# Gradient pass of a group-norm layer: one quotient computed from other operands, its additions and product shared between VectorE and GpSimd, one PSUM copy on ScalarE

## The chip, the cores and the metric

The kernel runs on one core of a Trainium2 chip. The metric is the device time of one execution in microseconds (us). Before the change three runs took 13412.26, 13426.72 and 13433.42 us; their median is 13426.72 us.

## The reference, cut to what matters

The program has a first layer (two blocks of convolution, attention and a gated unit on images of 2x64x256x256) and a second layer, which trains a small modifier for two steps and then applies it. The change lies in the gradient of that second layer:

```python
h = einsum('bchw,oc->bohw', x, w1);  group norm of h;  h = gn(h) * gn_w + gn_b
y = einsum('bohw,co->bchw', gelu(h), w2) + x
loss = mean((mean(y) - running_mean)**2) + mean((var(y) / (running_var + 1e-8) - 1)**2)
# two steps: gradient of the loss for w1, gn_w, gn_b, w2, momentum, new parameters
```

The gradient passes through gelu(z) = z * Phi(z), whose derivative is Phi(z) + z * density(z). The kernel has g = gelu(z) from ScalarE's table and needs Phi(z) = g / z.

## The kernel before, in words

`layer1` runs, for each of its two training steps, a forward pass over the image and then `backward`. `backward` works on units of two image rows (512 columns; with the two row parities a hidden tile is 128x1024 fp32). A strip has 4 units of each of two images, 8 units in all (`BODY`), and there are 16 strips, so 128 units a pass and 256 in both. Buffers go round in rings of 4 (`RING`).

There is no planner: each engine has its own written queue, made by calling its `step` for every index i. A step handles unit u in front and the unit v = u - 3 (`LAG`) at the back. Engines are tied together by counting semaphores alone.

- TensorE, a step in order: `ps_d` = w2 gradient product of unit v (L2403), turns of both halves of `g` of v (L2389), hidden product of u (L2222), turns of `ys` of v and `xs` of u, turns of both halves of `dh` of v (waiting until ScalarE has copied the turned `ys` and `xs` out of the two PSUM slots), output product of u (L2436), then the 16 accumulating products into `ps_e` of v (L2447, L2448), which wait for the copies of both turned halves of `dh`.
- ScalarE, a step in order: wait for the last products into `ps_e`, copies of the two turned halves of `g` (`gt`, L2457), `g` = Gelu, copy `yt`, copy `xt` (L2462), `z` = Identity (L2472), copy of the second turned half of `dh` (`dt`, L2457), `zz` = Square, `den` = `zz` + 1e-30 (L2495). In odd steps it then computes exp for two units (L2500). Gelu and Exp need a table load each, so there are two loads in two steps.
- VectorE, a step in order: `dh` (L2548) of v, `ys` (L2557) of u - 1, the sum of `ps_e` once in 4 units (L2565), reciprocal of the first half of `den` (L2568), copy of the first turned half of `dh` (`dt`, L2572), reciprocal of the second half (L2575), and the distribution value (`gz` + tiny) * `den` (L2578), where `gz` = g * z.
- GpSimd, a step in order: for unit u - 2 the tail z = density * z (L2513) and the derivative gz + z (L2517); for unit u `xb` (L2525) and gz = g * z (L2529).
- SyncE loads a strip of `xs` (L2382) after its last unit has been read by GpSimd and TensorE; the strip is needed again 4 units later.

"Odd" and "even" below are the parity of the step index; the exps stand at the end of odd steps.

Of the kernel before, what the change touches and what calls it, by code (L numbers as in the profile page):

```python
# [15 lines left out]
P = 128  # L16
# [15 lines left out]
TINY = 1e-30  # L32
# [6 lines left out]
ALU = mybir.AluOpType  # L39
# [4 lines left out]
def constants():  # L44

    p = np.arange(P)
    eye = np.eye(P)
    half = (p[:, None] // 64 == p[None, :] // 64)
    col = np.arange(512)
    parts = {  # L50
        "ident": eye,
        "ident2": np.vstack([np.eye(64)] * 2),
        "center": eye - half / 64.0,
        "mean": half / 64.0,
        "halves": (p[:, None] // 64 == np.arange(2)[None, :]) / 64.0,
        "pairmean": np.vstack([np.eye(64)] * 2) / 64.0,
        "group": (p[:, None] // GROUP == p[None, :] // GROUP) * 1.0,

        "vmask": (col[None, :64] % 16 // 8 == p[:, None] // 64) * 1.0,

        "kmask": (p[:, None] // 16 % 4 == np.arange(4)[None, :]) * 1.0,
        "lower": -1.0 * (p[:, None] % 16 == 8),
        "iota": np.tile(np.arange(64.0), (P, 1)),
        "pair": np.tile(np.eye(64), (2, 2)),
        "eps": np.full((P, 1), LN_EPS),
        "tiny": np.full((P, 1), TINY),
        "log_peak": np.full((P, 1), np.log(INV_SQRT_2PI)),

    }
    at, n = {}, 0  # L70
    for name, a in parts.items():
        at[name] = (n, n + a.shape[1])
        n += a.shape[1]
    return np.ascontiguousarray(np.hstack(list(parts.values())).astype(np.float32)), at
# [1667 lines left out]
def layer1(nc, I, sem, sbt, pst, clear, c, IMG, STAT, out):  # L1742
# [29 lines left out]
    acc = sbt(ctx, "acc", [P, N, P + 1])  # L1772
    m_loaded, m_link = sem("m_loaded"), sem("m_link")
    S = {k: sem("m_" + k) for k in """in_loaded0 in_loaded1 out_stored0 out_stored1 turned copied gram_done summed
        h_done gelu_ready z_ready zz_ready den_ready gz_ready density_ready tail_ready inverse_ready phi_ready
        xb_free xb_ready dgelu_ready y_done y_ready stats_ready d_done dh_ready ef_done out_ready
        turned_x turned_y turned_g0 turned_g1 turned_d0 turned_d1
        copied_x copied_y copied_g0 copied_g1 copied_d0 copied_d1""".split()}
# [542 lines left out]
def backward(nc, sbt, pst, clear, c, S, allsems, x_in, prm, w1t, w2n, sc, bi, ab, dhs, acct):  # L2321
# [4 lines left out]

    names = """h_done gelu_ready z_ready zz_ready den_ready gz_ready density_ready tail_ready inverse_ready phi_ready
        dgelu_ready y_done xb_ready y_ready d_done dh_ready ef_done summed  # L2330
        turned_x turned_y turned_g0 turned_g1 turned_d0 turned_d1
        copied_x copied_y copied_g0 copied_g1 copied_d0 copied_d1""".split()
# [1 line left out]
    RING, LAG = 4, 3  # L2334
# [18 lines left out]
    with ExitStack() as ctx:  # L2353
# [19 lines left out]
        with nc.Block() as block:  # L2373
# [79 lines left out]
            @block.scalar  # L2453
            def _(act):
                def copy_hidden(v, dst, slot, name):
                    act.wait_ge(S["turned_" + name], v + DONE)
                    nc.scalar.copy(dst, pt[:, slot, :].rearrange("p (b c) -> p b c", b=4)  # L2457
                                   ).then_inc(S["copied_" + name], 1)

                def copy_channels(v, dst, slot, name):  # L2460
                    act.wait_ge(S["turned_" + name], v + DONE)
                    nc.scalar.copy(dst, pt[:, slot, :].rearrange("p (b a c) -> p b a c", b=4, a=2)  # L2462
                                   ).then_inc(S["copied_" + name], 1)

                def step(s, i, real):
                    u = s * BODY + i
                    v = u - LAG
                    n, k = place(i)
                    front, back = real(0), real(LAG)

                    def affine(dst, func, name):
                        nc.scalar.activation(dst[:, i % RING, :, :], ph[:, :, :], func, bias=bi[:, n:n + 1],  # L2472
                                             scale=sc[:, n:n + 1]).then_inc(S[name], 1)

                    if back:
                        act.wait_ge(S["ef_done"], v - 1 + DONE)
                        copy_hidden(v, gt[:, 0, :, :], 0, "g0")
                        copy_hidden(v, gt[:, 1, :, :], 1, "g1")
                    if front:
                        act.wait_ge(S["h_done"], u + DONE)  # L2480
                        act.wait_ge(S["turned_g1"], u - RING + DONE)
                        act.wait_ge(S["dgelu_ready"], u - RING + DONE)
                        affine(g, ACT.Gelu, "gelu_ready")
                    if back:
                        copy_channels(v, yt[:, :, :, :], 0, "y")
                    if front:
                        act.wait_ge(S["ef_done"], u - RING + DONE)
                        copy_channels(u, xt[:, i % RING, :, :, :], 1, "x")
                        affine(z, ACT.Identity, "z_ready")
                    if back:  # L2490
                        copy_hidden(v, dt[:, 1, :, :], 1, "d1")
                    if front:
                        affine(zz, ACT.Square, "zz_ready")
                        act.wait_ge(S["zz_ready"], u + DONE)
                        nc.scalar.activation(den[:, i % RING, :, :], zz[:, i % RING, :, :], ACT.Identity, bias=c("tiny")  # L2495
                                             ).then_inc(S["den_ready"], 1)
                        if i % 2 == 1:
                            act.wait_ge(S["den_ready"], u + DONE)
                            for j in ((i - 1) % RING, i % RING):
                                nc.scalar.activation(zz[:, j, :, :], zz[:, j, :, :], ACT.Exp, bias=c("log_peak"),  # L2500
                                                     scale=-0.5).then_inc(S["density_ready"], 1)

                steps(act, step)

            @block.gpsimd
            def _(pool):
                def step(s, i, real):
                    u = s * BODY + i
                    if real(2):
                        w, r = u - 2, (i - 2) % RING  # L2510
                        pool.wait_ge(S["density_ready"], w + DONE)
                        pool.wait_ge(S["gz_ready"], w + DONE)
                        nc.gpsimd.tensor_tensor(z[:, r, :, :], zz[:, r, :, :], z[:, r, :, :], ALU.mult  # L2513
                                                ).then_inc(S["tail_ready"], 1)
                        pool.wait_ge(S["tail_ready"], w + DONE)
                        pool.wait_ge(S["phi_ready"], w + DONE)
                        nc.gpsimd.tensor_tensor(gz[:, r, :, :], gz[:, r, :, :], z[:, r, :, :], ALU.add  # L2517
                                                ).then_inc(S["dgelu_ready"], 1)
                    if real(0):
                        n, k = place(i)  # L2520
                        if k == 0:
                            pool.wait_ge(S[f"in_loaded{n}"], s * 16 + 16)
                        pool.wait_ge(S["y_ready"], u - 2 + DONE)
                        pool.sem_inc(S["xb_free"], 1)
                        nc.gpsimd.tensor_scalar(as_rows(xb[:, i % 2, :]), rows(xs, n, k), ab[:, 1:2], ab[:, 0:1],  # L2525
                                                ALU.mult, ALU.add).then_inc(S["xb_ready"], 1)
                        pool.wait_ge(S["z_ready"], u + DONE)
                        pool.wait_ge(S["dh_ready"], u - RING + DONE)
                        nc.gpsimd.tensor_tensor(gz[:, i % RING, :, :], g[:, i % RING, :, :], z[:, i % RING, :, :], ALU.mult  # L2529
                                                ).then_inc(S["gz_ready"], 1)  # L2530

                steps(pool, step)

# [1 line left out]
            def _(dve):  # L2535
                def step(s, i, real):
# [27 lines left out]
                        dve.wait_ge(S["summed"], sums - 1 + DONE)  # L2564
                        nc.vector.tensor_tensor(acct[:, n, :], acct[:, n, :], pe_[:, :], ALU.add).then_inc(S["summed"], 1)  # L2565
                    if real(1):
                        dve.wait_ge(S["den_ready"], w + DONE)
                        nc.vector.reciprocal(den[:, r, 0, :], den[:, r, 0, :])  # L2568
                    if real(LAG):
                        dve.wait_ge(S["turned_d0"], v + DONE)  # L2570
                        dve.wait_ge(S["ef_done"], v - 1 + DONE)
                        nc.vector.tensor_copy(dt[:, 0, :, :], pt[:, 0, :].rearrange("p (b c) -> p b c", b=4)  # L2572
                                              ).then_inc(S["copied_d0"], 1)
                    if real(1):
                        nc.vector.reciprocal(den[:, r, 1, :], den[:, r, 1, :]).then_inc(S["inverse_ready"], 1)  # L2575
                        dve.wait_ge(S["inverse_ready"], w + DONE)
                        dve.wait_ge(S["gz_ready"], w + DONE)
                        nc.vector.scalar_tensor_tensor(gz[:, r, :, :], gz[:, r, :, :], TINY / 2, den[:, r, :, :],  # L2578
                                                       ALU.add, ALU.mult).then_inc(S["phi_ready"], 1)

                steps(dve, step)
_INS = ["x"] + [f"L0_conv_{k}" for k in "pos_w pos_b ln1_g ln1_b qkv_w qkv_b lepe_w lepe_b wo_w wo_b ln2_g ln2_b fc1_w fc1_b pw_w dw_w dw_b fc2_w fc2_b".split()] + [
# [27 lines left out]
```

## Time and profile before

| | before |
|---|---|
| median of three runs | 13426.72 us |
| the profiled execution's own time | 13424.91 us |
| its span | 13423.1 us |
| granted TensorE clock, mean | 0.952 |
| busy: TensorE, VectorE, ScalarE, GpSimd | 11985.0, 7809.1, 6245.2, 3397.9 us |

The span is cut into stages that follow one another. The two backward passes are the stretches in which `den` and `gz` are written; they run at about 9820 to 11250 us and 11640 to 13070 us. Busy time is the time in which at least one instruction of the engine runs. A timeline row gives the start in us from the span's start, the duration in us, engine, line, operation and tiles, and in brackets how long the engine was idle before it and what ended the wait.

### The profile page before, as it was taken

How to read it: one execution, taken by the hardware profiler on the slowest of the kernel's cores; microseconds unless marked ns; L12 is line 12 of the kernel's file. 1: busy time of each engine (PE TensorE's matmuls, PEld its weight loads, DVE VectorE, ACT ScalarE, POOL GpSimd, SP SyncE). 2: the span in 40 equal slices, each digit the busy share in tenths (PEclk: the TensorE clock that was granted, in tenths of full speed). 3: DMA queues.
4: the chain of work that ended last, by engine and by line, in shares of the span. 5: the costliest groups of instructions: out<-in, count | busy, mean ns of one | idle time of the engine just before them, and what ended most of it. 6: DMA issues, size and time to landing. Idle time of an engine off the chain costs nothing. (4 is left out here: it accounts for less than half of the span.)

```text
span 13423.1 us, 177177 instructions
## 1 busy us (share of the span) xinstructions
PE 11985.0 (89%) x61006; PEld 6021.4 (45%) x61006; DVE 7809.1 (58%) x9701; ACT 6245.2 (47%) x8062; POOL 3397.9 (25%) x2078
## 2 busy tenths in 40 slices
PE   7989999899899899899998998998878887788878
PEld 4545444445533255455553454335335553255542
DVE  3445555424555544455553255553489997699992
ACT  2435555303422134355551043222478886688875
POOL 2320000000032233100000001321057773277760
PEclk9999999999999899999999999999989998899999
DMA  4542222497733255422226975333310001200006
GB/s 124 168 155 68 75 75 74 116 229 244 256 112 112 78 151 168 128 77 78 75 68 164 228 275 195 112 111 123 109 41 25 24 23 46 76 25 22 25 16 200
DMA packets 999952, 1500.22 MB, mean 112 GB/s; under 512 B 93424, under 2 KB 887088, under 8 KB 897200
## 3 DMA queue, kind: packets, MB, share of 16 engines
q1 hardware_dynamic: 931504, 1428.12, 35.6%
q10 hardware_dynamic: 68096, 67.12, 1.6%
q8 instruction: 256, 4.19, 0.1%
q14 instruction: 96, 0.79, 0.0%
HBM read 839.98 MB, written 655.10 MB: 111 GB/s over the span
## 5 line engine op out<-in xcount | busy, mean ns | idle before, releaser
L1197 DVE TENSOR_REDUCE a_mx<-ps_p 128x8 f32<-128x512 f32 x2048 | 1320.5, 687 | 1329.7 <-PE ps_p L1092 1329.5
L1161 ACT ACTIVATE a_pr<-ps_k 128x1024 f32<-128x1024 f32 x1024 | 1049.4, 1025 | 844.9 <-PE ps_k L1111 844.9
L1355 PE MATMUL ps_l<-l_v,l_band 128*128 128x512 f32 x2560 | 1109.1, 595 | 90.4 <-DMA l_v<-V 89.9
L1092 PE MATMUL ps_p<-a_kb,a_q 64*128 64x256 f32 x8192 | 1081.5, 383 | 89.6 <-issue 71.5
L1111 PE MATMUL ps_k<-a_qm,a_kb 64*128 64x512 f32 x4096 | 1138.8, 633 | 12.5 <-ACT a_pr L1161 12.5
L1092 PEld LDWEIGHTS ps_p<-a_kb,a_q 64*128 64x128 f32 x8192 | 797.1, 190 | 643.5 <-DVE a_mx L1197 311.0
L532 POOL TENSOR_TENSOR g_xd<-g_xs 128x1280 f32<-128x1280 f32 x64 | 149.5, 2337 | 3438.3 <-DMA g_x<-X 3438.3
L1670 ACT ACTIVATE g_ge<-g_xc,dwb 128x1024 f32<-128x1024 f32 x256 | 280.0, 1140 | 1548.4 <-DVE g_xc L1689 1548.3
L2568 DVE RECIPROCAL den<-den 128x512 f32<-128x512 f32 x256 | 854.9, 3339 | 3.0 <-ACT den L2495 3.0
L2575 DVE RECIPROCAL den<-den 128x512 f32<-128x512 f32 x256 | 853.8, 3335 | 0.0
L1508 ACT ACTIVATE x_sq<-ps_c 128x512 f32<-128x512 f32 x256 | 152.9, 597 | 1457.2 <-PE ps_c L1473 1457.2
L1355 PEld LDWEIGHTS ps_l<-l_v,l_band 128*128 128x128 f32 x2560 | 485.1, 190 | 714.5 <-issue 700.0
L2222 PE MATMUL ps_h<-xs,w1t 64*128 64x512 f32 x2560 | 727.0, 651 | 77.6 <-DMA xs<-IMG 72.1
L2513 POOL TENSOR_TENSOR z<-zz,z 128x1024 f32<-128x1024 f32 x256 | 638.7, 2495 | 360.9 <-ACT zz L2500 360.9
L2389 PE MATMUL ps_t<-cst,dh 128*128 128x128 f32 x2048 | 345.0, 321 | 389.2 <-ACT yt L2462 389.2
L2447 PEld LDWEIGHTS ps_e<-dt,xt 128*64 128x64 f32 x4096 | 541.0, 157 | 318.8 <-issue 162.9
L2529 POOL TENSOR_TENSOR gz<-g,z 128x1024 f32<-128x1024 f32 x256 | 604.1, 2360 | 283.7 <-ACT z L2472 283.6
L2447 PE MATMUL ps_e<-dt,xt 128*64 128x128 f32 x4096 | 577.5, 302 | 89.7 <-DVE dt L2572 86.5
L2517 POOL TENSOR_TENSOR gz<-gz,z 128x1024 f32<-128x1024 f32 x256 | 603.0, 2356 | 168.9 <-DVE gz L2578 158.7
L1386 DVE TENSOR_TENSOR l_a<-ps_l,l_a 128x512 f32<-128x512 f32 x256 | 176.9, 691 | 756.7 <-PE ps_l L1355 756.5
L1070 POOL TENSOR_TENSOR a_kb<-keys,cst 128x256 f32<-128x256 f32 x256 | 157.4, 615 | 1784.1 <-PE ps_k L1111 1581.4
L1111 PEld LDWEIGHTS ps_k<-a_qm,a_kb 64*128 64x128 f32 x4096 | 332.0, 186 | 609.9 <-ACT a_pr L1161 495.0
(364 smaller groups left out, 24907.0 us busy)
## 6 DMA issues: line engine op xcount, KB each, us to landing
xs<-IMG SPq DMA_DIRECT2D x192, 1024.0 KB, 4.9
AO<-a_ao SPq DMA_DIRECT2D x128, 1024.0 KB, 7.2
g_xs<-XH SPq DMA_DIRECT2D x64, 1280.0 KB, 6.1
X<-p_x SPq DMA_DIRECT2D x64, 1024.0 KB
XH<-p_xh SPq DMA_DIRECT2D x64, 1024.0 KB, 3.8
V<-p_v SPq DMA_DIRECT2D x64, 1024.0 KB, 3.8
a_xs<-XH SPq DMA_DIRECT2D x64, 1024.0 KB, 9.3
l_v<-V SPq DMA_DIRECT2D x256, 256.0 KB, 11.3
```

The lines of the kernel that those rows point to most:

```text
L1092: mm = nc.tensor.matmul(pp[:, k, t, :], q[rows_of, i % 4, px], kb[rows_of, i % 4, :, :].rearrange("p h k -> p (h k)"), start=True, stop=True)
L1111: mm = nc.tensor.matmul(pk[:, k, :], kb[rows_of, i % 4, 2 * pair:2 * pair + 2, :].rearrange("p h k -> p (h k)"), qm[rows_of, i % 2, WPIX * ...
L1161: nc.scalar.activation(pr[:, h, pair, :, :], pk[:, :, :], ACT.Exp).then_inc(S["probs_ready"], 1)
L1197: ins = nc.vector.reduce_max(mx[:, i % 2, 2 * g:2 * g + 2, 4 * k:4 * k + 4, 8], pp[:, k, :, :].rearrange("p t (h k) -> p t h k", h=4), AX.X)
L1355: mm = nc.tensor.matmul(out, matrix(x), source(x), start=(x == 0), stop=(x == 4))
L2222: mm = nc.tensor.matmul(ph[:, par, :], w1t[hp, :], xs[hp, n, UNIT * k:UNIT * k + UNIT, :], start=True, stop=True)
L2447: nc.tensor.matmul(pe_[0:64, :], xt[:, r, b, par, :], dt[:, par, b, :], **ends)
L2513: nc.gpsimd.tensor_tensor(z[:, r, :, :], zz[:, r, :, :], z[:, r, :, :], ALU.mult).then_inc(S["tail_ready"], 1)
L2517: nc.gpsimd.tensor_tensor(gz[:, r, :, :], gz[:, r, :, :], z[:, r, :, :], ALU.add).then_inc(S["dgelu_ready"], 1)
L2529: nc.gpsimd.tensor_tensor(gz[:, i % RING, :, :], g[:, i % RING, :, :], z[:, i % RING, :, :], ALU.mult).then_inc(S["gz_ready"], 1)
L2568: nc.vector.reciprocal(den[:, r, 0, :], den[:, r, 0, :])
L2575: nc.vector.reciprocal(den[:, r, 1, :], den[:, r, 1, :]).then_inc(S["inverse_ready"], 1)
```

## The change

The distribution value becomes (g + t) / (z + 2t) with t = 1e-30, in place of (g*z + t/2) / (z*z + t).

- ScalarE adds 2t to `z` in place (same line, same size) where it added t to `zz` into `den`. It also copies the first turned half of `dh` (`copy_hidden` with slot 0), just ahead of the second. Its exps no longer wait for the addition.
- VectorE takes the reciprocals of `z` into `den`, adds t to the first half of `g` into `gz` (a tensor_scalar of 128x512 between the two reciprocals), and no longer copies `dh` nor computes the product of 128x1024.
- GpSimd no longer computes g*z for unit u. For unit u - 2 it now adds t to the second half of `g` (tensor_scalar, 128x512) and multiplies by `den` (tensor_tensor, 128x1024), between the tail and the final addition. It waits for both reciprocals before the tail.

```diff
@@ ScalarE @@
                     if back:
+                        copy_hidden(v, dt[:, 0, :, :], 0, "d0")
                         copy_hidden(v, dt[:, 1, :, :], 1, "d1")
                     if front:
                         affine(zz, ACT.Square, "zz_ready")
                         act.wait_ge(S["zz_ready"], u + DONE)
-                        nc.scalar.activation(den[:, i % RING, :, :], zz[:, i % RING, :, :], ACT.Identity, bias=c("tiny")
-                                             ).then_inc(S["den_ready"], 1)
+                        act.wait_ge(S["z_ready"], u + DONE)
+                        nc.scalar.activation(z[:, i % RING, :, :], z[:, i % RING, :, :], ACT.Identity, bias=c("lift")
+                                             ).then_inc(S["lifted"], 1)
                         if i % 2 == 1:
-                            act.wait_ge(S["den_ready"], u + DONE)
                             for j in ((i - 1) % RING, i % RING):
...
@@ GpSimd @@
                         pool.wait_ge(S["density_ready"], w + DONE)
-                        pool.wait_ge(S["gz_ready"], w + DONE)
+                        pool.wait_ge(S["inverse_ready"], w + DONE)
                         nc.gpsimd.tensor_tensor(z[:, r, :, :], zz[:, r, :, :], z[:, r, :, :], ALU.mult
                                                 ).then_inc(S["tail_ready"], 1)
+                        pool.wait_ge(S["gelu_ready"], w + DONE)
+                        pool.wait_ge(S["dh_ready"], w - RING + DONE)
+                        pool.sem_inc(S["xb_free"], 1)
+                        nc.gpsimd.tensor_scalar(gz[:, r, 1, :], g[:, r, 1, :], c("tiny"), None, ALU.add).then_inc(S["gz_ready"], 1)
+                        pool.wait_ge(S["gz_ready"], w + DONE)
+                        nc.gpsimd.tensor_tensor(gz[:, r, :, :], gz[:, r, :, :], den[:, r, :, :], ALU.mult
+                                                ).then_inc(S["phi_ready"], 1)
                         pool.wait_ge(S["tail_ready"], w + DONE)
                         pool.wait_ge(S["phi_ready"], w + DONE)
                         nc.gpsimd.tensor_tensor(gz[:, r, :, :], gz[:, r, :, :], z[:, r, :, :], ALU.add
...
-                        pool.wait_ge(S["z_ready"], u + DONE)
-                        pool.wait_ge(S["dh_ready"], u - RING + DONE)
-                        nc.gpsimd.tensor_tensor(gz[:, i % RING, :, :], g[:, i % RING, :, :], z[:, i % RING, :, :], ALU.mult
-                                                ).then_inc(S["gz_ready"], 1)
@@ VectorE @@
                     if real(1):
-                        dve.wait_ge(S["den_ready"], w + DONE)
-                        nc.vector.reciprocal(den[:, r, 0, :], den[:, r, 0, :])
-                    if real(LAG):
-                        dve.wait_ge(S["turned_d0"], v + DONE)
-                        dve.wait_ge(S["ef_done"], v - 1 + DONE)
-                        nc.vector.tensor_copy(dt[:, 0, :, :], pt[:, 0, :].rearrange("p (b c) -> p b c", b=4)
-                                              ).then_inc(S["copied_d0"], 1)
+                        dve.wait_ge(S["lifted"], w + DONE)
+                        dve.wait_ge(S["phi_ready"], w - RING + DONE)
+                        nc.vector.reciprocal(den[:, r, 0, :], z[:, r, 0, :])
                     if real(1):
-                        nc.vector.reciprocal(den[:, r, 1, :], den[:, r, 1, :]).then_inc(S["inverse_ready"], 1)
-                        dve.wait_ge(S["inverse_ready"], w + DONE)
-                        dve.wait_ge(S["gz_ready"], w + DONE)
-                        nc.vector.scalar_tensor_tensor(gz[:, r, :, :], gz[:, r, :, :], TINY / 2, den[:, r, :, :],
-                                                       ALU.add, ALU.mult).then_inc(S["phi_ready"], 1)
+                        dve.wait_ge(S["gelu_ready"], w + DONE)
+                        dve.wait_ge(S["dh_ready"], w - RING + DONE)
+                        nc.vector.tensor_scalar(gz[:, r, 0, :], g[:, r, 0, :], c("tiny"), None, ALU.add)
+                    if real(1):
+                        nc.vector.reciprocal(den[:, r, 1, :], z[:, r, 1, :]).then_inc(S["inverse_ready"], 1)
```

The rest of the change declares the constant `lift` = 2e-30 and the semaphore `lifted` in place of `den_ready`.

## Rows read from the trace of the kernel before

**Rows 1.** The page: busy time of each engine over the whole span.
```profile
PE 11985.0 (89%) x61006; PEld 6021.4 (45%) x61006; DVE 7809.1 (58%) x9701; ACT 6245.2 (47%) x8062; POOL 3397.9 (25%) x2078
```

**Rows 2.** Windows, backward pass: length, PE, PEld, DVE, ACT, POOL busy, PEclk, DMA.
```profile
9900.00:11100.00 1200.00, 974.33 (x7352) 614.67 (x7352) 1171.42 (x785) 1019.72 (x1191) 858.60 (x434) 0.92 0.07 24
```

**Rows 3.** Tile den, same stretch: min/median/max ns, first and last start.
```profile
L2568 DVE RECIPROCAL den<-den x109: 3334/3340/3344, 9900.0 to 11098.6; 128x512 f32<-128x512 f32 x109
...
L2578 DVE SCALAR_TENSOR_TENSOR gz<-gz,den x108: 1224/1724/2698, 9908.8 to 11095.6; 128x1024 f32<-128x1024 f32 x108
```

**Rows 4.** Windows from one copy yt to the next, three steps in a row.
```profile
10501.72:10512.21 10.49, 9.74 (x68) 6.53 (x68) 10.25 (x9) 7.07 (x10) 8.47 (x6) 0.84 0.00 0
10512.21:10524.02 11.81, 8.40 (x68) 5.06 (x68) 11.78 (x8) 11.72 (x15) 7.39 (x5) 1.00 0.26 89
10524.02:10534.28 10.26, 9.50 (x68) 6.08 (x68) 9.44 (x8) 7.19 (x11) 8.12 (x5) 0.83 0.00 0
```

**Rows 5.** Timeline of ScalarE through the long interval (odd step, exps at its end).
```profile
10512.21 0.57 ACT L2462 COPY yt<-ps_t 128x512 f32<-128x512 f32 x1
...
10514.25 0.60 ACT L2457 COPY dt<-ps_t 128x512 f32<-128x512 f32 x1
10514.72 1.24 ACT L2472 ACTIVATE zz<-ps_h,bi,sc 128x1024 f32<-128x1024 f32 x1
...
10518.46 2.19 ACT L2500 ACTIVATE zz<-zz,cst 128x1024 f32<-128x1024 f32 x2
10520.55 1.05 ACT L2457 COPY gt<-ps_t 128x512 f32<-128x512 f32 x2
10521.62 1.28 ACT L2472 ACT_TABLE_LOAD   x1
10522.91 1.20 ACT L2472 ACTIVATE g<-ps_h,bi,sc 128x1024 f32<-128x1024 f32 x1
10524.02 0.57 ACT L2462 COPY yt<-ps_t 128x512 f32<-128x512 f32 x1
```

**Rows 6.** Timeline of all engines through the first short interval.
```profile
10502.35 1.14 PE L2389 MATMUL ps_t<-cst,dh 128*128 128x128 f32 x8 [2.34 <-ACT yt L2462]
...
10503.04 0.69 DVE L2572 COPY dt<-ps_t 128x512 f32<-128x512 f32 x1 [0.20 <-PE ps_t L2389]
...
10503.76 0.60 ACT L2457 COPY dt<-ps_t 128x512 f32<-128x512 f32 x1
...
10504.71 0.42 PE L2447 MATMUL ps_e<-dt,xt 128*64 128x128 f32 x1
...
10507.85 1.13 PE L2403 MATMUL ps_d<-ys,w2n 64*128 64x512 f32 x4
...
10509.64 1.21 DVE L2548 SCALAR_TENSOR_TENSOR dh<-ps_d,gz 128x1024 f32<-128x1024 f32 x1
10509.66 1.07 ACT L2457 COPY gt<-ps_t 128x512 f32<-128x512 f32 x2 [3.01 <-PE ps_t L2389]
```

**Rows 7.** Timeline: the products into ps_e in the long interval, and what follows.
```profile
10515.66 0.32 PE L2447 MATMUL ps_e<-dt,xt 128*64 128x128 f32 x1 [0.66 <-DVE dt L2572]
...
10517.55 1.13 PE L2403 MATMUL ps_d<-ys,w2n 64*128 64x512 f32 x4
```

**Rows 8.** Timeline of the second short interval: turns of dh, and what follows.
```profile
10524.65 1.97 PE L2389 MATMUL ps_t<-cst,dh 128*128 128x128 f32 x8 [2.34 <-ACT yt L2462]
...
10526.65 0.58 ACT L2457 COPY dt<-ps_t 128x512 f32<-128x512 f32 x1 [0.47 <-PE ps_t L2389]
...
10528.07 0.27 PE L2447 MATMUL ps_e<-dt,xt 128*64 128x128 f32 x1
```

**Rows 9.** Timeline: the tail on GpSimd after the exps, and the next dh.
```profile
10519.68 2.58 POOL L2513 TENSOR_TENSOR z<-zz,z 128x1024 f32<-128x1024 f32 x1 [2.86 <-ACT zz L2500]
...
10519.96 1.22 DVE L2548 SCALAR_TENSOR_TENSOR dh<-ps_d,gz 128x1024 f32<-128x1024 f32 x1
```

**Rows 10.** Groups over the whole span: busy us, mean ns of one, idle before.
```profile
L2578 DVE SCALAR_TENSOR_TENSOR gz<-gz,den 128x1024 f32<-128x1024 f32 x256 | 467.3, 1825 | 8.8
...
L2529 POOL TENSOR_TENSOR gz<-g,z 128x1024 f32<-128x1024 f32 x256 | 604.1, 2360 | 283.7 <-ACT z L2472 283.6
...
L2525 POOL TENSOR_SCALAR xb<-xs,ab 128x512 f32<-128x512 f32 x256 | 197.2, 770 | 963.1 <-DMA xs<-IMG 963.1
...
L2572 DVE COPY dt<-ps_t 128x512 f32<-128x512 f32 x256 | 167.9, 656 | 65.1 <-PE ps_t L2389 62.2
...
L1551 DVE COPY x_wide<-x_rstd 128x512 f32<-128x512 f32 x256 | 109.3, 427 | 26.3
```

More of the change, by code:

```diff
@@ L66, in constants @@
         "tiny": np.full((P, 1), TINY),
+        "lift": np.full((P, 1), 2 * TINY),
         "log_peak": np.full((P, 1), np.log(INV_SQRT_2PI)),
@@ L1774, in layer1 @@
     S = {k: sem("m_" + k) for k in """in_loaded0 in_loaded1 out_stored0 out_stored1 turned copied gram_done summed
-        h_done gelu_ready z_ready zz_ready den_ready gz_ready density_ready tail_ready inverse_ready phi_ready
+        h_done gelu_ready z_ready zz_ready lifted gz_ready density_ready tail_ready inverse_ready phi_ready
         xb_free xb_ready dgelu_ready y_done y_ready stats_ready d_done dh_ready ef_done out_ready
@@ L2321, in backward @@
 def backward(nc, sbt, pst, clear, c, S, allsems, x_in, prm, w1t, w2n, sc, bi, ab, dhs, acct):
-    names = """h_done gelu_ready z_ready zz_ready den_ready gz_ready density_ready tail_ready inverse_ready phi_ready
+    names = """h_done gelu_ready z_ready zz_ready lifted gz_ready density_ready tail_ready inverse_ready phi_ready
         dgelu_ready y_done xb_ready y_ready d_done dh_ready ef_done summed
```

## The prediction

> **What bounds the kernel now.** The page comes first, and it only says where not to look: over the whole span TensorE is busy 89% and VectorE 58% [rows 1], but the changed lines run in the two backward passes alone. A window inside the first pass is the view that counts: in 1200 us VectorE is busy 1171 us (98%), ScalarE 1020 (85%), TensorE 974 (81%, at a granted clock of 0.92), GpSimd 859 (72%) [rows 2]. The reciprocals start 108 times in 11098.6 - 9900.0 us, so one unit takes 11.10 us [rows 3].
>
> 98% looks like the bound. The next view to read is a step cut at a fixed point, the start of ScalarE's copy `yt`. The steps alternate: 10.49, 11.81, 10.26 us [rows 4], a pair therefore 22.19 us (11.81 and the mean of the two short ones, 10.38), which is twice the 11.10.
>
> - In the long interval ScalarE is busy 11.72 of 11.81 us [rows 4], one instruction behind the other from `yt` at 10512.21 to `yt` at 10524.02, without a bracket [rows 5]. It holds the exps and both table loads. TensorE runs at clock 1.00 there and is ahead. ScalarE is the chain.
> - In the short ones ScalarE is busy only 7.1 us. It stands 3.01 us before the copies `gt`, for a turn on TensorE [rows 6]. TensorE is busy 9.74 of 10.49 us at a mean granted clock of 0.84 (a stretch at the lower level, 1.2 GHz, after TensorE had idled 2.34 us before the turns of `dh`) [rows 4, 6]. The chain is: `yt` copied, turns of `dh`, both copies `dt`, products into `ps_e` (10504.71), `ps_d` (10507.85), turns of `g`, ScalarE again at 10509.66 [rows 6].
>
> VectorE is not in this ring. Its copy `dt` ends at 10503.73; ScalarE's `dt` ends at 10504.36 and is the later one [rows 6]. In the long interval VectorE's `dt` does hold the products back 0.66 us, but `ps_d` starts at 10517.55, the turns of `g` need about 1.8 us from there (10507.85 to 10509.66 in rows 6), so they are there at 10519.36, and ScalarE comes for them only at 10520.55 [rows 5 to 7]. VectorE's 98% is partly stretch: its product of 128x1024 takes from 1.22 to 2.70 us, median 1.72 [rows 3]. It is a follower with about 1 us of elastic time a pair.
>
> **The change part by part.** I count per pair of steps.
>
> 1. ScalarE gets the copy of the first turned half of `dh`, one per step. A copy of this size takes 0.60 us, but the next instruction starts 0.47 us behind it (10514.25 to 14.72) [rows 5]; the path pays 0.47 each.
>  - Long interval: ScalarE is full, so it pays all of it, +0.47. TensorE's earlier start of `ps_e` (VectorE's 0.66 us of delay goes) is worth nothing, since ScalarE comes later still.
>  - Short interval, when the slow-clock stretch lies on `ps_e` as in the first one: the second `dt` is what releases the products, and ends 0.47 later. The low stretch then covers fewer of them, so part comes back: between 0.22 (products that move from the low level to the high one cost half; by the spacing, 0.47 less about half) and 0.47. I take 0.35.
>  - Short interval, when the low stretch lies on the turns, as in the second: ScalarE waits 0.47 us for the second turn before its `dt` [rows 8], which is just the place of the new copy. `dt` ends at 10527.23 and `ps_e` begins 10528.07. Cost 0.
>  - The two kinds alternate, so the mean is (0.35 + 0) / 2 = +0.17. Bounds: 0 and 0.47, and below nothing if the low stretch moves off the path (the first rival).
> 2. ScalarE's addition to `z` in place of the one to `den`: same size, form and place, 0. The dropped wait before the exps: between 0 and 0.1 us; a table load stands there, and the other one starts behind `gt` only when that has ended (10521.60, load at 21.62) [rows 5], so 0.
> 3. VectorE loses a product (1.83 us) and a copy (0.66) per unit [rows 10] and gains an addition of 128x512. No such tensor_scalar stands in the trace; the nearest row is an SBUF-to-SBUF copy of that size at 0.43 us [rows 10], at the other end its PSUM copy of 0.66 and a whole GpSimd product (2.36) of waiting, 3.0. Value 0.43. Even the worst case exceeds the 2.49 us freed by only 0.5 us, in the steps where it happens. Effect on the ring: 0, because VectorE is not in it. `dh` stays where it is: it waits for `ps_d`, not for VectorE's queue.
>  The product stretches when GpSimd works, 1.22 to 2.70 us [rows 3]. The Trainium skill (SBUF — State Buffer, Who interferes with whom) says that two SBUF inputs on VectorE contend with GpSimd, the loser waiting for a whole instruction; the trace agrees, 2.70 against 1.22. By the same section a tensor_scalar can take both ports and contend as well, so the new addition may inherit the stall; the sum stays as it is.
> 4. GpSimd loses g*z (2.36) and gains a product of the same size and an addition (like `xb`, 0.77) [rows 10]: 3 x 2.36 + 2 x 0.77 = 8.6 us a unit, of 11.1. It has room, but the order is new: all three products now stand behind the exps. Tail starts at 10519.68 [rows 9]; + 2.36 x 3 + 0.77 + some 0.3 of waits = derivative at 10527.9. The `dh` that reads it starts one pair after 10509.64 [rows 6], at 10531.8: 3.9 us to spare. The second unit: + 0.77 for `xb` + 8.2 = 10536.9, against `dh` at 10519.96 + 22.2 = 10542.1 [rows 9]: 5 us. The wait for the reciprocals is met meanwhile, since they start right behind the addition to `z`. Queued behind the new waits is only `xb`, up to 4 us later, and with it SyncE's load, which has 4 units (44 us) of lead. Cost 0.
> 5. Ends of a pass: the last unit's derivative comes about 1 us later; +1 a pass, 2 in all.
>
> Sum: 0.47 + 0.17 = 0.64 us a pair. Of 64 pairs a pass, the first 3 and last 3 steps are not full, so about 62.5, 125 in both passes: 80 us. With the ends, 82. The profiled execution took 13424.9 us (span 13423.1 + 1.8 around it), 1.8 below the median of the runs: 13424.9 + 82 = 13507, and 13508.5 on the median's scale. I say 13508. The pair becomes 22.83 us.
>
> **Rivals.**
> - *TensorE's low stretch leaves the path.* There is one such stretch in each short interval and none in the long one (0.84, 1.00, 0.83) [rows 4]. A longer pair shifts it. At the full level the products into `ps_e` take 1.89 us to `ps_d` [rows 7] against 3.14 [rows 6]: 1.25 less, 9.24, and with the new copy fully exposed 9.71. Pair 12.28 + 9.71 = 21.99, 0.20 below 22.19: -25 us, 13402. It decides if the stretch is gone from over half of the short intervals. Against it: the idle gap of 2.34 us that precedes it stays, and a further one (before the turn of `ys`) grows by 0.47. Chance 0.10, half of it within the measurement's blur.
> - *VectorE is the bound after all.* Then its 2.49 - 0.43 = 2.06 us a unit would count until ScalarE's own work limits: (11.72 + 7.07 + 0.94) = 19.7 us a pair [rows 4], -2.5 x 125 = -310 us, 13115. Its 98% [rows 2] speaks for it, the bracket of 3.01 us on a turn with VectorE's `dt` long done speaks against it. Chance 0.04.
>  The Trainium skill (Perfetto Trace Analysis, Optimizing Scalar/DVE Operations) would have work moved off VectorE to ScalarE where VectorE is saturated. By that rule this change is a gain of the size above; row and rule part here, since the long interval has no ScalarE time free.
> - *GpSimd's derivative comes late.* It becomes the wait of `dh`, and through it of `ps_d` and the turns. It decides once the three products and the addition take over 3.9 us more than above, 12 us instead of 8.2. Each us beyond costs 125; with 1 us beyond, 13508 + 125 = 13633. For it: GpSimd goes from 3 to 3.5 operations a unit and meets VectorE at its port. Chance 0.05.
> - Within the forecast: only the long intervals pay, 125 x 0.47 + 2 = 61, 13487; both pay in full, 125 x 0.94 + 2 = 120, 13546.
>
> **How the numbers follow.** A change under 0.2% (27 us) can't be told from none. Forecast 0.78 (its own range 13480 to 13550), clock 0.10, VectorE 0.04, GpSimd 0.05, unknown 0.03. Slower: 0.78 + 0.05 - 0.01 = 0.82; same 0.08; faster 0.10. Range 13405 to 13570: the forecast's, widened down to the clock case and up by some 20 us for a slow stretch that lies worse.
>
> **What would show it.** The long interval is 12.28 us with ScalarE still full; the short ones 10.3 to 10.9 with ScalarE waiting some 2.5 us for a turn; a unit takes 11.4. VectorE falls from 98% to about 84% busy and gains waits (for the addition to `z`, for `ps_d`). GpSimd waits for the exps alone, and `dh` never waits for GpSimd. If the long interval stays at 11.81, step 1 is wrong; if `dh` waits for GpSimd, step 4 is; if the mean clock of short intervals rises above 0.9, the first rival holds.

## The result and the profile after

The changed kernel takes 13636.27 us (median of 4 runs, 13620.18 to 13637.78), the kernel before 13430.07: 206 us more, a ratio of 1.0153 with a 95% interval of 1.0136 to 1.0171. I had forecast slower, 82 us more, 13508 us, and a range that ended at 13570. Direction right, size wrong: the loss is 2.5 times the one predicted, and the time lies outside the range.

The stage window of the first backward pass of the changed kernel, columns as in [rows 2]:

```profile
9900.00:11100.00 1200.00, 965.75 (x6830) 614.97 (x6832) 909.68 (x628) 999.22 (x1209) 953.05 (x505) 0.86 0.06 22
```

VectorE has fallen from 98% to 76% busy, and the pass is slower all the same. The number to read is the last but two: TensorE's mean granted clock fell from 0.92 [rows 2] to 0.86.

The same windows as in [rows 4], from one copy `yt` to the next, changed kernel:

```profile
10508.10:10520.40 12.30, 8.40 (x68) 5.06 (x68) 11.83 (x9) 12.21 (x16) 7.58 (x6) 0.99 0.24 85
10520.40:10532.00 11.60, 10.84 (x68) 7.19 (x68) 6.18 (x5) 7.65 (x12) 11.37 (x6) 0.72 0.00 0
10532.00:10544.29 12.29, 8.40 (x68) 5.08 (x68) 11.89 (x9) 12.20 (x15) 7.55 (x6) 0.99 0.00 0
```

The long interval grew from 11.81 to 12.29 us, with ScalarE busy 12.21: 0.48, what was predicted. The short one grew from 10.38 (mean of 10.49 and 10.26) to 11.60: 1.22 us where I had put 0.17. TensorE is busy 10.84 of its 11.60 us, at a clock of 0.72. A pair is 23.89 us in place of 22.19. 1.70 x 125 = 212 us, close to the 206 measured; the first short intervals of a pass were shorter than 11.60 (shown further down).

Where the low clock lies, in the kernel before and then in the changed one; three windows each, cut at the ends of the low stretch.

```profile
10521.00:10524.40 3.40, 1.14 (x8) 0.84 (x8) 3.40 (x4) 3.37 (x5) 3.32 (x2) 1.00 0.00 0
10524.40:10527.80 3.40, 3.15 (x12) 2.10 (x14) 2.62 (x3) 2.94 (x5) 2.49 (x3) 0.50 0.00 0
10527.80:10541.00 13.20, 11.73 (x108) 7.32 (x105) 13.13 (x8) 10.53 (x13) 8.69 (x5) 1.00 0.00 0
```

```profile
10517.00:10520.20 3.20, 1.14 (x8) 0.84 (x8) 3.20 (x3) 3.17 (x5) 3.12 (x3) 0.99 0.00 0
10520.20:10526.90 6.70, 5.87 (x34) 4.31 (x36) 3.31 (x2) 5.67 (x8) 6.55 (x4) 0.50 0.00 0
10526.90:10540.00 13.10, 11.85 (x98) 7.12 (x94) 10.68 (x9) 10.12 (x13) 8.36 (x6) 1.00 0.00 0
10544.10:10550.80 6.70, 5.88 (x34) 4.32 (x36) 3.30 (x2) 5.66 (x8) 6.55 (x4) 0.50 0.00 0
```

Before, 3.4 us of each pair run at the lower level (0.50 is 1.2 GHz). After, 6.7 us do, and the next low stretch (the fourth line above) comes one pair of 23.9 us later. Before, the stretch lay alternately on the products into `ps_e` and on the turns, as the prediction had it. Now it begins 0.8 us ahead of the turns of `dh`, while TensorE still idles, and holds through the turns, the output product and most of the products into `ps_e`; it does so in every pair. The timeline of the changed kernel through that short interval:

```profile
10521.03 1.97 PE L2390 MATMUL ps_t<-cst,dh 128*128 128x128 f32 x8 [2.34 <-ACT yt L2463]
...
10522.44 1.18 ACT L2458 COPY dt<-ps_t 128x512 f32<-128x512 f32 x2
```

The idle gap ahead of the turns is 2.34 us, as it was [rows 6, 8]. The turns take 1.97 instead of 1.14 us, and the products that follow run from 10524.68 to 10527.70, 3.0 us; in the long interval they take 1.9.

Who waits for whom in the changed kernel, from 9900 to 11200 us (us in total, times, longest):

```profile
DVE dh L2553 <- PE ps_d L2404: 316.3, 106, 5.5
POOL z L2515 <- ACT zz L2502: 240.7, 54, 4.5
...
ACT gt L2458 <- PE ps_t L2390: 191.8, 55, 3.5
PE ps_t L2390 <- ACT yt L2463: 169.3, 109, 2.3
...
PE ps_t L2390 <- ACT gt L2458: 54.6, 54, 1.1
...
POOL z L2515 <- DVE den L2580: 0.9, 2, 0.4
```

TensorE and ScalarE wait for each other; VectorE waits for TensorE, up to 5.5 us at a time, and GpSimd for the exps. Nobody waits for VectorE or GpSimd but for 0.9 us.

### The profile page after: what moved, and what is told of

The parts are those of the page before. It is cut to its first block and busy times, and to the rows that moved or that the text cites. A ratio compares the mean times of both kernels' runs of the same rounds, so it can differ in the third digit from the quotient of the medians.

```text
span 13618.4 us, 177779 instructions
## 1 busy us (share of the span) xinstructions
PE 12119.2 (89%) x61006; PEld 6124.9 (45%) x61006; DVE 7355.8 (54%) x9445; ACT 6373.4 (47%) x8318; POOL 3785.2 (28%) x2334
## 5 line engine op out<-in xcount | busy, mean ns | idle before, releaser
L2574 DVE RECIPROCAL den<-z 128x512 f32<-128x512 f32 x256 | 856.0, 3344 | 3.2 <-ACT z L2498 3.2
L2580 DVE RECIPROCAL den<-z 128x512 f32<-128x512 f32 x256 | 854.1, 3336 | 0.0
L2515 POOL TENSOR_TENSOR z<-zz,z 128x1024 f32<-128x1024 f32 x256 | 603.3, 2357 | 579.9 <-ACT zz L2502 577.7
L2448 PEld LDWEIGHTS ps_e<-dt,xt 128*64 128x64 f32 x4096 | 598.0, 169 | 335.7 <-issue 236.7
L2390 PE MATMUL ps_t<-cst,dh 128*128 128x128 f32 x2048 | 392.3, 353 | 391.4 <-ACT yt L2463 387.7
L2553 DVE SCALAR_TENSOR_TENSOR dh<-ps_d,gz 128x1024 f32<-128x1024 f32 x256 | 313.1, 1223 | 735.7 <-PE ps_d L2404 712.9
L2448 PE MATMUL ps_e<-dt,xt 128*64 128x128 f32 x4096 | 630.2, 320 | 73.3 <-ACT dt L2458 71.5
L2449 PE MATMUL ps_e<-gt,yt 128*64 128x128 f32 x4096 | 632.3, 321 | 0.0
L2522 POOL TENSOR_TENSOR gz<-gz,den 128x1024 f32<-128x1024 f32 x256 | 610.1, 2383 | 21.4
```

The costliest lines, as they stand in the source:

```text
L2448: nc.tensor.matmul(pe_[0:64, :], xt[:, r, b, par, :], dt[:, par, b, :], **ends)
L2449: mm = nc.tensor.matmul(pe_[64:128, :], yt[:, b, par, :], gt[:, par, b, :], **ends)
L2522: nc.gpsimd.tensor_tensor(gz[:, r, :, :], gz[:, r, :, :], den[:, r, :, :], ALU.mult).then_inc(S["phi_ready"], 1)
L2574: nc.vector.reciprocal(den[:, r, 0, :], z[:, r, 0, :])
L2580: nc.vector.reciprocal(den[:, r, 1, :], z[:, r, 1, :]).then_inc(S["inverse_ready"], 1)
```

## The experiments

Two theories stood against each other. R: ScalarE's copy lengthens the ring of ScalarE and TensorE, and in the longer ring TensorE's low-clock stretch falls differently. V: the rebuilt queues of VectorE and GpSimd cost the time.

**The copy alone.** The kernel before, arithmetic untouched:

```diff
@@ ScalarE @@
                     if back:
+                        copy_hidden(v, dt[:, 0, :, :], 0, "d0")
                         copy_hidden(v, dt[:, 1, :, :], 1, "d1")
@@ VectorE @@
-                    if real(LAG):
-                        dve.wait_ge(S["turned_d0"], v + DONE)
-                        dve.wait_ge(S["ef_done"], v - 1 + DONE)
-                        nc.vector.tensor_copy(dt[:, 0, :, :], ...).then_inc(S["copied_d0"], 1)
```

> The kernel before with one edit: the first turned half of dh is copied by ScalarE, ahead of the second, and VectorE's copy goes. All arithmetic stays as before. Theory R (ScalarE's copy lengthens the ring, and a longer ring puts TensorE's low-clock stretch differently): long interval 12.28 us, short intervals 11.0 to 11.6 at a granted clock near 0.72, so 23.3 to 23.9 us a pair; 13,570 to 13,640 us. Rival V (the new waits and work of VectorE and GpSimd cost the time, the copy only what was predicted): 22.8 us a pair, 13,500 us, short intervals 10.3 to 10.7.

Measured: 13636.2 us, ratio 1.0151 (1.0134 to 1.0168), the same time as the whole change. Its intervals:

```profile
10409.82:10422.12 12.30, 8.41 (x68) 5.07 (x68) 12.27 (x8) 12.21 (x16) 6.62 (x3) 0.99 0.25 85
10422.12:10433.72 11.60, 10.84 (x68) 7.19 (x68) 8.73 (x6) 7.65 (x12) 9.95 (x6) 0.72 0.00 0
```

12.30 and 11.60, TensorE busy 10.84 at 0.72: to the hundredth the changed kernel's rows. Moving the one copy makes the whole loss. The short intervals come to this value step by step; the second and the third of this pass:

```profile
9873.32:9884.55 11.23, 10.48 (x68) 6.83 (x68) 8.83 (x7) 7.64 (x11) 9.95 (x6) 0.74 0.01 1
9896.85:9908.26 11.41, 10.65 (x68) 7.00 (x68) 8.71 (x6) 7.65 (x11) 9.95 (x6) 0.73 0.00 1
```

**The copy undone.** The changed kernel, with VectorE's copy put back behind its first reciprocal (the diff above the other way round).

> The changed kernel with one part undone: VectorE again copies the first turned half of dh, behind its first reciprocal. The new quotient, the addition and the product on GpSimd stay. Theory R: the long interval returns to 11.81 us and the short ones to 10.2 to 10.5, 22.2 us a pair, 13,430 us within 25. Rival V: the short intervals stay near 11.6, so 23.4 us a pair and 13,580 us.

Measured: 13435.9 us against 13434.02 of the kernel before in the same comparison, ratio 1.0001 (0.9992 to 1.0011).

```profile
10404.72:10415.22 10.50, 9.74 (x68) 6.50 (x68) 9.75 (x9) 7.09 (x10) 9.83 (x6) 0.84 0.00 0
10415.22:10427.04 11.82, 8.40 (x68) 5.06 (x68) 11.49 (x8) 11.72 (x14) 10.22 (x7) 1.00 0.26 89
10427.04:10437.28 10.24, 9.48 (x68) 6.09 (x68) 8.37 (x7) 7.20 (x10) 7.33 (x4) 0.83 0.00 0
```

These are [rows 4] again, within 0.02 us. The new quotient and the work moved to GpSimd are worth nothing here that can be seen, in either direction (within about 0.1% by the interval); V is out.

**In which interval the copy does it.** Two kernels from the one before, ScalarE copying the first half in steps of one parity and VectorE in the others:

```diff
                     if back:
+                        if i % 2 == 1:        # the other kernel: == 0
+                            copy_hidden(v, dt[:, 0, :, :], 0, "d0")
                         copy_hidden(v, dt[:, 1, :, :], 1, "d1")
@@ VectorE @@
-                    if real(LAG):
+                    if real(LAG) and i % 2 == 0:        # the other kernel: == 1
                         dve.wait_ge(S["turned_d0"], v + DONE)
```

Odd steps alone (the long interval):

> The kernel before; the first turned half of dh is copied by ScalarE in odd steps alone (the long interval), by VectorE in even ones. Theory L (the longer long interval, with more idle time of TensorE in it, brings the second low-clock stretch): long 12.29, short 11.4 to 11.6, 13,610 to 13,640 us. Theory S (the copy in the short interval brings it): long 12.29, short 10.3 to 10.5, so +0.47 x 125 = 60 us, 13,490 us.

Even steps alone (the short interval):

> The kernel before; ScalarE copies the first turned half of dh in even steps alone (the short interval), VectorE in odd ones. Theory L: long 11.81, short 10.3 to 10.8, 13,430 to 13,460 us. Theory S: short 11.4 to 11.6, 13,560 to 13,590 us.

Measured: odd 13634.14 us, ratio 1.0150 (1.0133 to 1.0167); even 13428.58 us, ratio 0.9996 (0.9987 to 1.0006). One short and one long interval of the odd kernel, then two short ones of the even kernel:

```profile
10408.30:10419.89 11.59, 10.83 (x68) 7.18 (x68) 9.26 (x8) 7.19 (x10) 9.00 (x6) 0.72 0.00 0
10419.89:10432.19 12.30, 8.40 (x68) 5.06 (x68) 11.78 (x7) 12.21 (x15) 6.61 (x3) 0.99 0.25 85
```

```profile
10402.88:10413.03 10.15, 9.39 (x68) 6.07 (x68) 8.74 (x8) 7.66 (x12) 9.02 (x5) 0.83 0.00 0
...
10424.83:10435.45 10.62, 9.86 (x68) 6.18 (x68) 8.73 (x7) 7.57 (x12) 9.41 (x6) 0.84 0.00 0
```

The copy in the short interval is free: 10.15 and 10.62, mean 10.38, what the short ones had before. The copy in the long interval costs 0.48 where it stands and 1.2 us in the short interval behind it, in which not one instruction differs from the kernel before. Theory L holds: the change in the long interval brings the second low stretch. Whether it does so by the idle time of TensorE that it adds there, or by the new length of the pair, no run separates.

**TensorE's gap filled.** The changed kernel, with idle time on TensorE turned into work whose result is overwritten. The gap ahead of the turns of `dh` begins before `yt`, where the intervals are cut, so the extra transposes stand in the row of the long interval (84 products in place of 68):

```diff
                         turn(rows(xs, n, k).rearrange("p r w -> p (r w)"), 1, "turned_x")
+                    if front and back and i % 2 == 0:
+                        pe.wait_ge(S["y_ready"], u - 1 + DONE)
+                        for b in range(16):
+                            nc.tensor.transpose(py[:, P * (b % 4):P * (b % 4) + P], c("ident"), c("ident"))
```

> The changed kernel plus 16 transposes of the identity into ps_y on TensorE, in even steps, between the turn of xs and the turns of dh, where TensorE has idled 2.34 us. They fill the gap and their result is overwritten. Theory R: the granted clock of the short interval rises from 0.72 to over 0.95 and the interval falls from 11.60 to 9.6 to 9.8 us; the long one stays at 12.29; 22.0 us a pair, 13,400 us. Rival V: the short interval is set by waits for VectorE or GpSimd and stays within 0.3 us of 11.60; 13,600 to 13,640 us.

Measured: 13385.46 us, ratio to the kernel before 0.9963 (0.9951 to 0.9976).

```profile
10404.70:10414.24 9.54, 8.32 (x69) 5.10 (x68) 6.18 (x6) 7.57 (x12) 9.31 (x6) 1.00 0.00 0
10414.24:10426.53 12.29, 10.11 (x84) 6.81 (x84) 11.46 (x9) 12.20 (x16) 9.65 (x6) 1.00 0.25 85
```

The clock is 1.00 in both, the short interval 9.54 instead of 11.60. 16 more transposes a pair give TensorE more to do and make the kernel 251 us faster than the change alone. The long interval did not move: that one is ScalarE's.

With 8 in place of 16:

> As e3_after_warm with 8 transposes in place of 16: about half of the 2.34 us gap is filled. If each idle us left counts in proportion, the short interval is about halfway, 10.5 us, and the time 13,500 us. If the clock only falls where the gap is nearly whole, it is 9.54 as in e3 and the time 13,385 us.

Measured: 13387.98 us, ratio 0.9965 (0.9951 to 0.9979). Its short intervals are the same:

```profile
10403.15:10412.69 9.54, 8.28 (x68) 5.10 (x68) 6.19 (x6) 7.57 (x11) 9.31 (x6) 1.00 0.00 0
```

The loss is not in proportion to the idle time left, and the gap need not be nearly full either; half the filling removed all of it.

**Both edits: copy undone and gap filled.**

> Both edits together: VectorE copies the first turned half of dh again and the 16 transposes fill TensorE's gap. Theory R: long interval 11.81, short 9.2 to 9.4 us, 21.1 us a pair; 125 x (22.19 - 21.1) = 136 us less than the kernel before, 13,290 us. Rival V: 23.4 us a pair and 13,580 us.

Measured: 13265.8 us, ratio 0.9878 (0.9861 to 0.9894), the best of the study, 168 us below the kernel before. That is 24 us less than I expected, as the short interval came down to 9.05 us and not to 9.2 to 9.4.

```profile
10402.95:10414.77 11.82, 10.11 (x84) 6.83 (x84) 11.78 (x8) 11.73 (x14) 10.51 (x7) 1.00 0.00 0
10414.77:10423.82 9.05, 8.32 (x69) 5.11 (x68) 7.42 (x8) 7.08 (x10) 8.46 (x5) 1.00 0.00 0
```

**The gap filled in the kernel before.** This asks whether VectorE's relief is worth something once the clock is out of the way.

> The kernel before plus the 16 transposes of the identity in TensorE's gap (even steps). Run e4_back_warm has the same ring but VectorE relieved of its product. If VectorE's queue was only a follower (theory R), its own work takes over as soon as the clock is no longer the limit: pair 21.3 to 21.8 us, VectorE over 98% busy, 13,330 to 13,380 us, so 60 to 120 us slower than e4. Rival (VectorE never matters): 20.87 us a pair as in e4, 13,266 us.

Measured: 13480.38 us, ratio 1.0032 (1.0021 to 1.0044): slower than before. Both sides missed it. The stage window and the waits in it:

```profile
9900.00:11000.00 1100.00, 933.58 (x7400) 620.18 (x7400) 1081.03 (x710) 921.86 (x1074) 769.16 (x390) 0.96 0.07 24
```

```profile
PE ps_e L2451 <- DVE dt L2576: 72.7, 48, 2.1
...
PE ps_y L2426 <- DVE ys L2561: 40.2, 25, 2.1
```

VectorE is busy 1081 of 1100 us, and TensorE waits for it in two places: for its `dt` (48 times), and at L2426 for the `ys` that my filling waits for (25 times). The clock is 0.96, so this run did not get the clock out of the way either. The second wait is of my making, so the filling was put into `ps_d` instead, behind the wait for `dh` that the turns have anyway, and cut to 12 transposes:

> The kernel before plus 12 transposes of the identity in TensorE's gap, now written into ps_d and behind a wait for dh, which the turns that follow have anyway; run e5 wrote 16 into ps_y behind a wait for ys. Theory A (e5 was slow because its own wait put VectorE's queue on TensorE's path): ps_e and the fill no longer stand for ys; pair 21.5 to 21.9 us, set by VectorE, 13,350 to 13,400 us. Theory B (VectorE's queue is full as it is, 21.7 us a pair and its product stretched to more than that when the ring runs ahead of it): 22.2 to 22.4 us a pair and 13,430 to 13,480 us wherever the fill is put.

> Run e4 (VectorE's copy back, new quotient) with the same fill of 12 transposes into ps_d. Both theories: VectorE is relieved, so the place of the fill does not matter: long interval 11.82, short 9.05, 13,266 us within 20. If it is slower by over 0.2%, the fill's wait matters for this kernel too.

Measured: 13407.01 us, ratio 0.9977 (0.9967 to 0.9987), for the kernel before with this filling; 13273.73 us, ratio 0.9881 (0.9864 to 0.9897), for the one with the new quotient and VectorE's copy. The second is within 8 us of what was expected. The first has this stage window and this wait:

```profile
9900.00:11000.00 1100.00, 905.35 (x7430) 584.35 (x7430) 1096.53 (x726) 945.61 (x1102) 799.39 (x401) 0.99 0.07 25
```

```profile
PE ps_e L2451 <- DVE dt L2576: 107.1, 76, 2.1
```

VectorE is busy 1096.5 of 1100 us at a TensorE clock of 0.99, and TensorE waits for its `dt` 76 times. The intervals are uneven, 22.0 us a pair, between what my two theories gave. The second filling is 73 us better than the first; its place, its wait and its number of transposes changed together, and with them the clock (0.96 to 0.99), so these 73 us are not divided among them. What is left above 13273.73 goes with VectorE's full queue. At a nearly full clock the new quotient is worth 13407.01 - 13273.73 = 133 us; at the old clock it was worth nothing.

## Why the prediction was right or wrong

- *What bounds the kernel.* Right. The ring of ScalarE and TensorE sets the pair and VectorE's 98% was a follower's. The second experiment shows it best: VectorE relieved, time unchanged. The rival that VectorE is the bound is out at this clock; with the clock held near 1.00, VectorE does hold the pair back (the run at 13407.01 us).
- *Step 1, long interval.* Right: 0.47 forecast, 0.48 measured, and nothing gained from the earlier products.
- *Step 1, short interval.* This is the step that failed. I put 0 to 0.47, mean 0.17, from where the low-clock stretch lies, and took the stretch itself as given: one of 3.4 us in each pair, as in [rows 4]. It measured 1.22. The odd-steps experiment shows that the size came from the long interval and not from the copy in the short one, for which I had charged 0.17 and which cost nothing (mean 10.38 before and with the even-steps copy). The filled gap shows that all of it is clock: without the low stretch the short interval is 9.54. So the sum's term of 0.17 was the cost of the wrong thing, and the 20 us that the range added for "a slow stretch that lies worse" stood for what measured (1.22 - 0.17) x 125 = 131 us. A bound for a longer stretch stood in the trace before, at the start of the pass, ahead of the stretches that I read:

```profile
9879.42:9891.10 11.68, 10.92 (x68) 7.27 (x68) 10.28 (x9) 7.19 (x11) 9.02 (x6) 0.71 0.01 1
```

 This is a short interval of 11.68 us at a clock of 0.71, with the old instructions; the next short ones of that pass are back at 10.2 to 10.5. With it the upper end would have been (0.47 + 1.30) x 125 = 221 us more, about 13,650.
- *The clock rival.* It came nearest to the mechanism (a longer pair shifts the stretch), with a chance of 0.10, and priced it with one sign only. Both signs occur. The first short intervals of the changed kernel's first pass show the kinds, with the columns as above:

```profile
9856.79:9867.23 10.44, 9.69 (x68) 5.94 (x68) 9.89 (x7) 7.56 (x11) 9.77 (x6) 0.84 0.05 20
9879.52:9889.06 9.54, 8.29 (x68) 5.11 (x68) 6.30 (x6) 7.57 (x11) 9.31 (x6) 1.00 0.01 2
9901.36:9911.76 10.40, 9.65 (x68) 5.95 (x68) 6.08 (x5) 7.56 (x11) 10.17 (x6) 0.84 0.01 2
9924.05:9934.68 10.63, 9.87 (x68) 6.20 (x68) 8.61 (x7) 7.57 (x12) 9.96 (x6) 0.84 0.01 2
9946.98:9958.57 11.59, 10.83 (x68) 7.18 (x68) 8.63 (x7) 7.65 (x12) 10.91 (x6) 0.72 0.00 0
```

 9.54 at full clock (the rival said 9.71), 10.4 to 10.6 with a stretch like that of before (the forecast's case), then 11.59, and 11.6 for the rest of the pass. This pass began near the forecast and settled in the worst of the three states; the second pass has a short interval of 11.31 at a clock of 0.74 at its start and goes to 11.60. The copy alone and the odd-steps copy, the two other kernels with a long interval of 12.3 us and no filling, settled there too, 23.89 us a pair. Why it settles there and not at 9.54 was not tested and stays open; that it needs neither the new quotient nor GpSimd's new work is shown by the copy alone.
- *A price that fits by accident.* The rival that GpSimd's derivative comes late was priced at 13633 for 1 us beyond its bound, 3 us from the measured time. Its mechanism is not what happened: `dh` waits for `ps_d` alone, and the copy alone, with GpSimd's queue untouched, takes 13636.2 us.
- *Step 2.* Right as far as seen: the table load stands directly behind the addition, and nothing is gained.
- *Step 3.* Right for the ring, 0. VectorE is busy 76% of the stage, where I had said about 84%. The addition itself takes 0.39 to 2.37 us (median 0.61), where I took 0.43, with 3.0 (a copy of 0.66 and a wait of 2.36) as the far end:

```profile
L2520 POOL TENSOR_SCALAR gz<-g,cst x101: 1547/1558/1577, 9899.4 to 11091.9; 128x512 f32<-128x512 f32 x101
L2578 DVE TENSOR_SCALAR gz<-g,cst x101: 387/610/2374, 9900.7 to 11093.2; 128x512 f32<-128x512 f32 x101
```

 By the Trainium skill (SBUF — State Buffer, Who interferes with whom) a tensor_scalar on VectorE can take the port pair that it shares with GpSimd, and the one that issues second then waits. The spread of 0.39 to 2.37 us fits that; no run here takes GpSimd away to show it.
- *Step 4.* Right in its result, wrong in a size: GpSimd's addition takes 1.56 us, not 0.77 as `xb` does. The derivative is there 8.9 us after the tail's start (10516.07 to 10524.96) instead of 8.2, still 4.0 us ahead of the `dh` at 10528.93 that reads it. `dh` waits for `ps_d` alone, as said.
- *Step 5* can't be told from the rest at this size.

## What to carry to other kernels

An engine at 98% can be a follower, as VectorE was here. Look for the ring by cutting the steady state at one repeated instruction, and ask in each piece which engine works without waiting. Here, work taken off an engine outside the ring was worth nothing (ratio 1.0001), and work put onto the engine that was full was paid in full (0.48 us, 0.47 forecast). Where TensorE's mean clock is below 1 in a periodic loop, a longer period can change how much of it runs at the lower level by more than the edit itself, as here (1.22 us against 0.48). So give that a bound on both sides, and look for one in the pairs at the start of the pass, where this trace had it. A few transposes of a constant in TensorE's idle gap held the clock up: 251 us in the changed kernel, and 168 us below the kernel before once VectorE had its copy back. In the kernel before, with VectorE's queue full, a filling of 16 behind a wait for VectorE's `ys` cost 46 us and one of 12 behind the wait for `dh` gained 31, so the filling has to be tried too.

## What the runs showed of the hardware that I had not expected

- A copy that lengthened one interval by 0.48 us doubled the low-clock time of TensorE in each pair, from 3.4 to 6.7 us, with the idle gap of 2.34 us ahead of the turns unchanged.
- The loop goes to the longer low stretch step by step and stays there: with the copy alone the short intervals are 11.23, 11.41 and later 11.60 us. The kernel before has such an interval too (11.68 us) and leaves it again.
- 8 transposes per pair in that gap (of 2.34 us) held the granted clock at 1.00 as well as 16 did.
- GpSimd's tensor_scalar of 128x512 fp32 took 1.56 us with one operation and 0.77 us as `xb` with two [rows 10]. Why is open.
